# GpSimd begins a quad of row gathers only when the quad in front has landed, in layers 2 and 3 of a graph network

## The edit

In the layers l = 1 and l = 2 GpSimd waits, ahead of the four gathers of a quad, until all four gathers of the quad in front of it have landed. For the first quad of a layer that is the last quad of the layer before. The other two layers are unchanged.

```diff
                     for q in range(QB):
                         s = q % RING
                         pool.wait_ge(src_idx_ready, NQ * l + n * QB + q + 1)
+                        if l in (1, 2):
+                            pool.wait_ge(gathered[(q - 1) % RING],
+                                         16 * TQ * ((NQ // RING) * l + (QB // RING) * n + (q - 1) // RING + 1))
                         pool.sem_inc(pool_step, 1)
                         for t in range(TQ):
                             pool.indirect_dma_start(
```

## What the kernel has to compute

```python
x = layernorm(x + segment_sum(edge_weight[:, None] * x[src], dst))      # l = 0

h = ln(x); xl = h @ W_l + b_l; xr = h @ W_r + b_r                       # l = 1, attention
e = leaky_relu(xl[src] + xr[dst])
alpha = einsum('ehc,hc->eh', e, att)
a = segment_softmax(alpha, dst)
x = layernorm(2 * x + relu(segment_sum(xl[src] * a, dst) + bias))

h = relu(concat(x[src], x[dst], edge_rel) @ W1 + b1)                    # l = 2, messages
msg = relu(h @ W2 + b2)
u = x + relu(segment_sum(msg, dst) @ Wn + bn)
x = layernorm(x + layernorm(u) * gamma + beta)

nsum = segment_sum(x[src], dst)                                         # l = 3
# three gated branches of x and nsum / degree, then a last layernorm
```

## Baseline

| | before |
|---|---|
| time, median of 3 runs | 4791.76 us (4790.55 to 4797.53) |
| the profiled execution | 4785.18 us, span 4783.4 us |
| TensorE busy | 3029.7 us (63%) |
| VectorE busy | 2245.8 us (47%) |
| ScalarE busy | 1116.9 us (23%) |
| GpSimd busy | 3406.9 us (71%) |
| DMA, over the span | 663.99 MB, mean 139 GB/s |
| the chain that ended last, by engine | GpSimd 55%, issue 24%, TensorE 8%, VectorE 5%, DMA 4% |
| the chain by line, its first | GpSimd g L442, 51% |

### One profiled run, no edit

The page is one execution under the profiler, slowest core; times in us unless marked ns, Lnnn a source line. Parts: engine busy times, 40 slices in busy tenths (PEclk is TensorE's granted clock), DMA queues, the critical chain, the costliest instruction groups (busy, mean ns, idle before and its releaser), DMA issues.

```text
span 4783.4 us, 76059 instructions
## 1 busy us (share of the span) xinstructions
PE 3029.7 (63%) x18493; PEld 2664.3 (56%) x18493; DVE 2245.8 (47%) x6640; ACT 1116.9 (23%) x3073; POOL 3406.9 (71%) x3514
## 2 busy tenths in 40 slices
PE   4555555534888888887368888888734554455543
PEld 3444444422777788786258888888733443334443
DVE  7444444445677777775534444444361112111227
ACT  1111111101233333332122222222241111212115
POOL 7777777756777777775677777777737777777761
PEclk7555555556788888887679999999955555555566
DMA  6473333322676777774267777777513333333321
GB/s 151 120 215 105 105 105 105 105 53 81 180 192 186 189 192 187 186 188 116 60 167 204 208 208 206 207 205 207 145 49 100 105 103 105 105 103 105 104 58 39
DMA packets 899701, 663.99 MB, mean 139 GB/s; under 512 B 109871, under 2 KB 829405, under 8 KB 899566
## 3 DMA queue, kind: packets, MB, share of 16 engines
q10 hardware_dynamic: 495632, 295.95, 21.7%
q0 software_dynamic: 113792, 229.18, 19.3%
q1 hardware_dynamic: 290142, 137.51, 10.4%
HBM read 414.27 MB, written 247.94 MB: 138 GB/s over the span
## 4 chain that ended last, share of the span: by engine, by line
POOL 55%; issue 24%; PE 8%; DVE 5%; DMA 4%; ACT 1%; DVEq 1%; POOLq 1%; ACTq 0%; SPq 0%
POOL g L442 51%; PE bank L523 7%; POOL agg L484 2%; DMA g<-xl,srcq 2%; PE bank L528 1%; POOL b_by_rank L493 1%; POOL partial L473 1%; DVE bst L1157 1%; POOL xr_by_rank L493 1%; DVE quads L1121 0%; DMA agg<-partial,nidx 0%; DMA g<-a_src,srcq 0%; POOLq L439 0%; DMA g<-in_x,srcq 0%; ACT part_s L780 0%
## 5 line engine op out<-in xcount | busy, mean ns | idle before, releaser
L523 PE MATMUL bank<-g,quads 128*128 128x128 f32 x3136 | 794.3, 434 | 978.0 <-DMA g<-x,srcq 407.7
L523 PEld LDWEIGHTS bank<-g,quads 128*128 128x128 f32 x3136 | 686.2, 323 | 1082.4 <-issue 1040.6
L442 POOL DMA_INDIRECT g<-xl,srcq x784 | 787.0, 1004 | 241.9 <-issue 231.0
L442 POOL DMA_INDIRECT g<-x,srcq x784 | 747.3, 953 | 279.8 <-issue 237.4
L442 POOL DMA_INDIRECT g<-a_src,srcq x784 | 757.1, 966 | 239.0 <-issue 237.7
L442 POOL DMA_INDIRECT g<-in_x,srcq x784 | 743.1, 948 | 244.6 <-issue 238.0
L528 PE MATMUL bank<-ident,g 128*128 128x128 f32 x1568 | 471.8, 301 | 298.4 <-DMA g<-a_src,srcq 124.9
L523 PE MATMUL bank<-quads,work 128*128 128x128 f32 x3136 | 638.6, 296 | 0.0
L796 ACT COPY srcq<-srct 128x4 int32 (+1 forms) x784 | 149.7, 191 | 1751.8 <-PE bank L523 1588.6
L523 PEld LDWEIGHTS bank<-quads,work 128*128 128x128 f32 x3136 | 535.8, 214 | 0.0
L523 PE MATMUL bank<-msg,quads 128*128 128x144 f32 (+1 forms) x3136 | 493.8, 304 | 2.2 <-issue 1.3
(11 more groups left out here) (302 smaller groups left out, 4345.7 us busy)
## 6 DMA issues: line engine op xcount, KB each, us to landing
partial<-part_s ACTq DMA_DIRECT2D x588, 256.0 KB
partial<-part_s ACTq DMA_DIRECT2D x196, 288.0 KB
work<-local_rank ACTq DMA_DIRECT2D x392, 128.0 KB
work<-xr_by_rank SPq DMA_DIRECT2D x784, 64.0 KB
work<-b_by_rank SPq DMA_DIRECT2D x784, 64.0 KB
work<-in_rel_t ACTq DMA_DIRECT2D x196, 128.0 KB
g<-in_x,srcq POOLq DMA_INDIRECT x784
g<-xl,srcq POOLq DMA_INDIRECT x784
```

The source lines that it names most:

```text
L442: pool.indirect_dma_start(g[:, s * TQ + t, :], None, table, bass.IndirectOffsetOnAxis(srcq[:, s * TQ + t:s * TQ + t + 1].bitcast(U32), 0), ...
L523: return nc.tensor.matmul(to, lhsT, rhs, start=start, stop=stop, skip_group_check=True)
```

## Measured

Change in run time: +21.9%.

| | before | after |
|---|---|---|
| time, median | 4791.48 us (4786.92 to 4797.53) | 5840.3 us (5829.08 to 5849.57) |
| ratio, 95% interval | 1 | 1.2187 [1.2173, 1.2201] |
| span of the profiled execution | 4783.4 us | 5828.2 us |
| GpSimd busy | 3406.9 us (71%) | 3395.4 us (58%) |
| TensorE busy | 3029.7 us (63%) | 3482.5 us (60%) |

The change makes the kernel 22% slower. The view of the tile `g` of the kernel after answers to the earlier trace rows; it gives the duration of one gather (least, median, greatest, in ns) and the first and last start.

The account below looks back on a forecast made before the run. GpSimd's gathers bound both layers; an exposed landing of 2.4 us makes a quad 7.1 us, adding 365 and 395 us, +760 us in sum, near 5550 us. Predicted 5560 us, range 5430 to 5740, slower 0.97.

Parts of the forecast that it names:

- The main cause: Both layers: the landing of each quad's last gather comes between two quads, on the path that sets the end; +760 us.
- GpSimd's pace as the base: Both layers: GpSimd sets the pace; a quad takes 5.24 and 5.08 us, close to four issues with 0.30 us between.
- the sum: 196 quads of 7.1 us take 1390 us, 365 us more in one layer and 395 in the other: +760 us.
- The gap of 2.4 us: Between quads in both layers: GpSimd stands 2.4 us for the last gather's landing, making a quad 7.1 us.
- the share falls with the pace: Both layers: landing under DMA share of 0.71 to 0.77 may take longer, but that share falls; no size given.
- The clock: TensorE, both layers: more idle may lower its clock; at half clock a quad needs 7.7 and 8.7 us.
- The strongest way to the other side: Gathers land before the next issue anyway and issues take 0.944 us: some 40 us saved, 4750 us; faster 0.02.
- a bad case at 5800 us: Both layers: a lasting low TensorE clock, with TensorE slower than GpSimd's pace, would give up to 5800 us.

## Looking back

### Why the forecast had the direction and the mechanism right and the size too small

**The main cause.** GpSimd sets the pace of both layers, and the change puts the landing of a quad's last gather between two quads (a quad is four gathers of 128 rows, and a layer has 196 quads). The idle time at the borders of quads grew from 62.6 to 486.4 us in the second layer (l = 1) and from 59.7 to 668.1 us in the third (l = 2); that is 1032 of the 1045 us by which the profiled execution became longer. With the same number of waits, each on the quad two in front, the kernel took 4797.65 us, within 0.2% of the 4792.77 us that the kernel before took beside it. So a wait that is already met costs nothing, and the loss is the time for which GpSimd stands until a landing and then takes up its work again. In the trace of the changed kernel the landing came 1.72 and 2.64 us in the mean after the end of the last gather's issue in the two layers, and the next issue 0.78 us behind it.

**GpSimd's pace as the base: right, its size a little small.** The forecast built a quad from four issues of 0.944 us and three pauses of 0.30. In the second layer an issue takes 1.004 us in the mean, before and after, since about one in ten takes 1.4 us. The quad of before was therefore 5.24 us there and not 4.98, and the sum left 0.26 us x 196 = 51 us out on one side of its subtraction. The right way was to add the growth of the gap to the measured 5.24 us. In the third layer the same slip was 0.1 us x 196 = 20 us, of which 13 came back, since the issues got shorter there (0.966 to 0.949 us).

**The gap of 2.4 us: right in the second layer, wrong in the third.** It measured 2.49 us in the second. The agreement owes something to luck: the forecast took an early gather of the layer as its measure, whose reader began 2.4 us after its issue, while in the middle of the layers of the kernel before the landing itself took 2.6 and 3.2 us in the median, before the 0.78 us to a next issue. In the second layer the landing became shorter under the slower pace, 1.6 us in the median, as the forecast had it. The Trainium skill has for a DMA issued by GpSimd a fixed part of about 2.0 us, setup and completion, that doesn't scale with the size ("DMA: Bandwidth & Descriptors", in the anatomy of one DMA). The trace has more: counted from the start of its issue, which takes 0.94 us, a last gather of the second layer landed after 2.5 us in the median, with 64 KB moved in that time.

In the third layer the gap measured 3.43 us, 1.03 us more than assumed, and this term alone is 1.03 x 195 = 201 us of the 280 that the forecast of 5560 us was short. **The step that failed** is that landing may take longer under load but "the share falls with the pace": on this ground the forecast put a longer landing at nothing. The mean DMA share did fall, from 0.77 to 0.47, and yet at every second border the landing still took about 3.6 us. What counted was the traffic in the few microseconds in which the last gather moves: ScalarE issues 512 KB of store and loads after TensorE has worked on a quad, at times just beside the last gather of the next. With these transfers held back until the gathers had landed, all else as in the changed kernel, the gap was 2.59 us, a quad of the third layer took 7.33 us instead of 8.17, and the kernel 5682.89 us instead of 5840.3. With only the two loads of 128 KB held it took 5727.43 us, with only the window loads of 256 KB held, which SyncE issues earlier, 5822.33 us.

**The clock: it fell, but not with the effect that was named.** The forecast feared that TensorE at half clock would need 7.7 to 8.7 us for a quad and set the pace itself. The granted clock fell to 0.70 and 0.83, and yet the time was idle time of GpSimd at the landings, with the gaps summing to the loss. TensorE itself waited for gathers, in the third layer for 567 us (21.8 of them at the layer's start) where it waited 125 us before; the first row is of the kernel before, the second of the one after (us in total, times, longest):

```profile
PE bank L528 <- DMA g<-a_src,srcq: 124.9, 141, 3.2
...
PE bank L531 <- DMA g<-a_src,srcq: 566.8, 185, 21.8
```

The clock seems to act through the time at which it lets the next transfers be issued. Ahead of its other work on a quad, TensorE flips (transposes) the gathered rows and adds the rows of the destinations. Of 194 quads of the third layer that can be followed in the trace, it did this for 98 at full clock, in 1.7 us from first to last flip, and the gap behind them was 4.33 us; for 96 it took 3.2 us, at a granted clock of 0.5, and the gap behind them was 2.52 us. The last gather of the next quad is issued by 5.2 us after the first flip in either case, but ScalarE's store goes out 4.1 us after the first flip of a quick quad and 6.3 us after that of a slow one (medians), so once ahead of that point and once behind it. Read in order: a long gap, in which TensorE stands idle, ends with the clock at 0.5 (0.50 in a 1 us stretch in which TensorE was idle throughout); the slow work puts ScalarE's transfers behind the last gather; the gap that follows is short, and the clock is back at 1.0 for the next quad; its quick work has them issued ahead of the last gather again. This would make the gaps alternate. With the transfers held the clock still changed (125 quads quick, 69 slow), but the gaps behind them were 2.61 and 2.55 us: the clock has no hold on the gap once the transfers don't. That the clock drives the alternation is read from this pattern and not shown; a run with the clock held at one level was not made. In the second layer every quad's flips took about 1.7 us, and its gaps did not alternate.

**The strongest way to the other side** was that landings are hidden under the next issue anyway. They were hidden when a full quad of issues stood in between, in the run with the wait two quads in front, and not otherwise.

**Range.** The 5840 us lie above the 5740 us named as the upper end. The text itself priced a bad case at 5800 us, for a reason that didn't come about, and put a landing under load at nothing, though the trace before had it: 3.2 us from the end of a last gather's issue to its landing in the third layer, in the median.

### What to carry to other kernels

A semaphore wait that makes an issuing engine stand until its own DMA has landed costs the whole landing each time and the time to the next issue besides, here 2.5 and 3.4 us in the mean on periods of 5.2 and 5.1; one more transfer group under way, with the wait on the quad two in front, made the same wait free. Price such a wait by the traffic at the moment in which the awaited transfer moves, not by the mean DMA share of the stage: look at which transfers other engines issue within about 1 us of it. And add a new gap to the measured period, not to a period rebuilt from median durations.

### What the runs showed beyond what was expected

- Two loads of 128 KB and a store of 256 KB, issued between 1.1 us before and 0.5 us after the end of a gather's issue, put off its landing by 1.9 us (gaps of 4.36 against 2.46 us in the mean). Holding the loads alone brought three quarters of the gain of holding all three, at half of the bytes. Holding the four window loads with 256 KB in all, which begin to be issued about 2.2 us before that point (3508.47 against 3510.70), brought 31 us in the layer where holding the three brought 164. The Trainium skill says that inside each DMA engine the queues of GpSimd's DMAs and of the others are separate and are served in turn ("DMA: Bandwidth & Descriptors", SWDGE vs HWDGE vs iDMA); that a gather on a queue of its own still lands late beside others agrees with it, and no run here tells how the turns are taken.
- A stage can settle into a cycle of two steps, here 16.3 us for two quads. Gap, clock and issue times go together in it; that they keep each other going is the reading above, not shown by a run.
- From the landing of the gathers to GpSimd's next issue 0.78 us went by at almost every border of the four kernels with the wait on the quad in front, whatever the landing took, where two issues without such a wait stand 0.30 us apart.
- In the changed kernel one gather in 92, inside a quad, begins 1.79 us after the one ahead instead of 0.30, eight times in each of the two changed layers and never in its other two, or in these two of the kernel before. With the wait on the quad two in front a pause of 1.1 to 1.8 us inside a quad came three times in the two layers. In the changed kernel this is 12 us a layer; its cause is open.
- All 66 gathers of the second layer before, and all 81 after, whose issue took over 1.3 us ran beside VectorE's product of `g` and `ex` (0.68 us) and the scans behind it. Of the 245 and 223 gathers that ran beside that product, the long ones are those whose issue began up to 0.2 us after the product did: of those that began 0.05 to 0.2 us after it all were long, 65 before and 71 after, and of those that began at another time none but 1 and 10, within 0.05 us of its start. Whether the product lengthens them was not tried.
